# A recurrent kernel with three changes: a new beginning, a step tail in two parts of 64 columns, and a scaled copy issued one step later

## The chip, the core and the metric

The kernel runs on one core of one Trainium2 chip. The metric is device time in microseconds (us). Before the change the median of three runs is 1183.84 us (1182.33 to 1184.61). The engines are called by their short names: PE is TensorE, DVE is VectorE, ACT is ScalarE, POOL is GpSimd, SP is SyncE, which only issues DMAs here.

## What is computed

Two layers with a residual each, over x of shape (32, 512, 512): 32 sequences, 512 time steps, 512 features.

```python
# layer 0: a linear map, scaled by a condition y on both sides
ys = y / sqrt(512)
d = rsqrt(einsum('bi,io->bo', ys * ys, weight * weight) + 1e-8)
x = x + einsum('bsi,io->bso', x * ys[:, None, :], weight) * d[:, None, :]
# layer 1: a tanh recurrence over the 512 time steps, starting from h0 = cond
xw = einsum('ntd,dh->nth', x, Wx) + b
h_t = tanh(xw_t + h_{t-1} @ Wh)          # 512 times, one after the other
x = x + h
```

Only the product with Wh and the tanh behind it form a chain: step t+1 cannot begin before h of step t is there. All the rest can be computed ahead.

## The kernel before

The 512 time steps are cut into 32 blocks of 16 steps. A "window" n is the time in which the recurrence of block n runs. Beside it, the products of the next blocks are computed: y (the product with weight) for blocks n+1 and n+2, and xw (the product with Wx) for block n+1. These products run in 16-bit parts: each f32 operand is scaled by a power of two and split into a high and a low f16 part, and three f16 products stand for one f32 product. The recurrence itself (`chain`, L741 to L749) is an f32 product of 128 columns, and the first block's y and xw are plain f32 products.

Nothing schedules the work at run time. Each engine has one instruction queue that is written out by hand, and it takes its instructions strictly in that order; semaphores join the queues. In a window each engine goes through the 16 steps:

- PE: `chain(n, t)` (waits for h of the step before, `h_turned`), then six passes out of `fill(n)` (each pass is four matmuls of 512 columns, one per group of 32 columns of the array). 96 passes are to be done in a window, six in each of 16 steps. In the last window nothing is left to fill, and three passes are run only to keep the engine busy (`keep_warm`).
- DVE: adds xw to the product (L526), a maximum of one step's x for a later block (`max_step`, L434), waits for the tanh, transposes h into `h_t` (L533), and then one or two pieces of other work: `scale_y` (L507, writes yd), `turn_x` (L426), `turn_xwb` (L512), `turn_out` (L518), small steps of the power-of-two scale.
- ACT: `tanh` (L287), then at some steps a piece of other work. At steps 1, 3, 5 and 7 this is `x1_high` for c = 0, 1, 2, 3: two activations, `x1_hi` (the high part, L301) and `x1_s` (the scaled f32 copy, L303).
- POOL: a queue of additions and subtractions of 512 columns that is not tied to steps. In a window: `sum_out(n-1, 3)`, then for c = 0 and 1 `sum_x1` (L357, x1 = yd + x) and `x1_low` (L361, `x1_s` minus `x1_hi`), then `sum_out(n, 0)` (L378), then `sum_x1` and `x1_low` for c = 2 and 3, then `sum_out(n, 1)` and the work for block n+2 (L368, L373). In window 0 a `w_low` (L351, the low part of Wx) stands ahead of each `sum_x1`.

So c = 2 goes round like this: ACT writes `x1_s` of c = 1, POOL subtracts (L361), POOL adds up a piece of the output (L378), POOL makes x1 of c = 2 (L357), and ACT reads that (L301). In the trace `x_t<-yd,x_t` is `sum_x1`, `x_lo<-x_s,x_hi` is `x1_low`, `x_hi` and `x_s` are the two activations of `x1_high`.

The beginning (all that lies before the first addition of the recurrence) is written in order as well: x of block 0 arrives in one piece (4 DMAs, one per group of 32 partitions), is transposed and scaled (L426, L586), goes through 16 f32 passes of PE (L673; `y_ps` for c = 0 and 1, `xw_ps` for c = 2 and 3), and DVE finds meanwhile the maxima of the weights, from which the powers of two come (L592 to L635). Then ACT splits `weight` (L275, L283), DVE computes `ys_s` (L489), POOL and ACT make the operands of y for block 1 (L368, L293), ACT adds the bias to xw (L309). Wx is split on ACT within window 0.

Of the kernel before, what the change touches and what calls it, by code (L numbers as in the profile page):

```python
# [39 lines left out]
def build(nc, x, cond, w0, wx, wh, bias, out):  # L40
# [13 lines left out]
    with ExitStack() as ctx:  # L54
# [89 lines left out]
        wtop_step = sem("wtop_step")  # L144
        wtop_summed = sem("wtop_summed")
# [19 lines left out]
        xs0_done = sem("xs0_done")  # L165
        xs_scaled = sem("xs_scaled")
# [43 lines left out]
        def _(sp):  # L210
# [8 lines left out]
            def load_quarter(m, q, n, t):  # L219
# [3 lines left out]
                sp.wait_ge(h_turned, STEPS * n + t + 1)  # L223
# [614 lines left out]
```

## Time and profile before

| what | us |
|---|---|
| median of 3 runs | 1183.84 |
| the profiled execution: its time | 1184.04 |
| its span in the trace | 1182.0 |
| first addition of the recurrence (window 0 begins) | 56.72 |
| PE busy | 1144.7 (97% of the span) |
| DVE busy | 749.5 (63%) |
| ACT busy | 469.3 (40%) |
| POOL busy | 769.4 (65%) |

The chain of work that ended last is on PE for 91% of the span: `z` (the recurrence's product) 37%, `xw_ps` 27%, `y_ps` 27%. DVE has 3% of it, POOL 2%, ACT 1%. A busy share does not say that an engine works at its peak, so the time of a step is read from the start of one addition (L526) to the start of the next. "Idle before" in a row is the time for which the engine stood still just before that instruction, and the name behind the arrow is the instruction that released it.

### The profile page before, as it was taken

The numbers are of one execution on the slowest core, as the hardware profiler recorded it, in microseconds if no ns is written. First come the engines' busy times: TensorE is split into PE (matmuls) and PEld (weight loads), VectorE is DVE, ScalarE is ACT, GpSimd is POOL, SyncE is SP. The second block draws the span as 40 slices with busy tenths as digits, with TensorE's granted clock in tenths as the row PEclk, the third lists the DMA queues.
The fourth block names the chain that finished last, engine by engine and source line by source line (L and its number), as shares of the span: only waits on it lengthen the run. The fifth ranks groups of instructions, "written<-read, shape, count | busy, mean of one in ns | idle before, by whom it ended". The sixth has DMA issues, their size and how long they took to land.

```text
span 1182.0 us, 64016 instructions
## 1 busy us (share of the span) xinstructions
PE 1144.7 (97%) x28896; PEld 770.4 (65%) x28896; DVE 749.5 (63%) x2315; ACT 469.3 (40%) x1037; POOL 769.4 (65%) x636
## 2 busy tenths in 40 slices
PE   4889999999999999999999999999999999999986
PEld 1356666666666666666666666666666666666654
DVE  5556666666666666666666666666666666665443
ACT  1353444443444444343444344444434344433421
POOL 0576676776676776667677667677766767766721
PEclk9999999999999999999999999999999999999999
DMA  9312222222222222222222222222222222210111
GB/s 200 61 40 55 67 66 66 65 66 54 60 71 69 66 58 66 58 65 66 66 68 63 58 56 72 67 66 59 63 60 64 66 67 65 66 30 22 38 39 47
DMA packets 148890, 74.48 MB, mean 63 GB/s; under 512 B 15876, under 2 KB 147080, under 8 KB 148616
## 3 DMA queue, kind: packets, MB, share of 16 engines
q1 hardware_dynamic: 148040, 69.34, 24.4%
q8 instruction: 226, 3.70, 1.4%
q10 hardware_dynamic: 576, 1.05, 0.4%
q14 instruction: 48, 0.39, 0.1%
HBM read 36.77 MB, written 33.55 MB: 59 GB/s over the span
## 4 chain that ended last, share of the span: by engine, by line
PE 91%; DVE 3%; POOL 2%; issue 1%; ACT 1%; DMA 1%; SPq 0%; POOLq 0%; DVEq 0%
PE z L747 37%; PE xw_ps L673 27%; PE y_ps L673 27%; DMA x_in<-in_x_dram 1%; POOL xs L368 0%; POOL x_t L357 0%; POOL wx_lo L351 0%; DVE xmax L440 0%; DVE x_t L426 0%; ACT h_r L287 0%; DVE z L526 0%; DVE h_t L533 0%; ACT x_hi L301 0%; POOL o_t L378 0%; DVE xs L586 0%
## 5 line engine op out<-in xcount | busy, mean ns | idle before, releaser
L747 PE MATMUL z<-wh_sb,h_t 128*32 128x128 f32 x16384 | 542.3, 273 | 11.7 <-DVE h_t L533 11.7
L747 PEld LDWEIGHTS z<-wh_sb,h_t 128*32 128x32 f32 x16384 | 421.5, 109 | 162.9 <-DVE h_t L533 162.7
L287 ACT ACTIVATE h_r<-z 128x128 f32<-128x128 f32 x512 | 141.1, 276 | 621.3 <-DVE z L526 621.3
L526 DVE TENSOR_TENSOR z<-z,xwb 128x128 f32<-128x128 f32 x512 | 153.4, 300 | 304.4 <-PE z L747 304.4
L361 POOL TENSOR_TENSOR x_lo<-x_s,x_hi 128x512 f16<-128x512 f32 x124 | 144.1, 1162 | 179.3 <-ACT x_s L303 179.3
L378 POOL TENSOR_TENSOR o_t<-h_t,x_t 128x512 f32<-128x512 f32 x128 | 163.8, 1280 | 120.8 <-DVE h_t L533 96.0
L533 DVE STREAM_TRANSPOSE h_t<-h_r 128x128 f32<-128x128 f32 x512 | 159.6, 312 | 99.4 <-ACT h_r L287 99.4
L673 PE MATMUL y_ps<-xs_hi,w_hi 128*32 128x512 f16 x2176 | 211.2, 379 | 0.0
L673 PE MATMUL xw_ps<-x_hi,wx_lo 128*32 128x512 f16 x1984 | 197.9, 379 | 0.0
L673 PE MATMUL xw_ps<-x_hi,wx_hi 128*32 128x512 f16 x1984 | 197.9, 379 | 0.0
L673 PE MATMUL xw_ps<-x_lo,wx_hi 128*32 128x512 f16 x1984 | 197.9, 379 | 0.0
L673 PE MATMUL y_ps<-xs_lo,w_hi 128*32 128x512 f16 x1984 | 197.9, 379 | 0.0
L673 PE MATMUL y_ps<-xs_hi,w_lo 128*32 128x512 f16 x1984 | 197.8, 379 | 0.0
L357 POOL TENSOR_TENSOR x_t<-yd,x_t 128x512 f32<-128x512 f32 x124 | 158.8, 1280 | 57.3 <-DVE yd L507 57.3
L368 POOL TENSOR_TENSOR xs<-x_t,ys_s 128x512 f32<-128x512 f32 x124 | 158.6, 1289 | 6.7 <-DVE ys_s L489 1.8
L373 POOL TENSOR_TENSOR xs_lo<-xs,xs_hi 128x512 f16<-128x512 f32 x124 | 143.3, 1166 | 2.6
L434 DVE TENSOR_REDUCE xmax<-x_in 128x1 f32<-128x128 f32 x464 | 128.0, 276 | 0.9
L301 ACT ACTIVATE x_hi<-x_t,x_up 128x512 f16<-128x512 f32 x124 | 89.6, 722 | 46.9 <-POOL x_t L357 39.1
L314 ACT ACTIVATE xwb_t<-xw_ps,bias_t,xw_down 128x512 f32<-128x512 f32 x124 | 95.7, 772 | 0.0
L512 DVE STREAM_TRANSPOSE xwb<-xwb_t 128x512 f32<-128x512 f32 x128 | 85.7, 670 | 10.0 <-ACT xwb_t L309 10.0
L673 PEld LDWEIGHTS xw_ps<-x_lo,wx_hi 128*32 128x32 f16 x1984 | 58.0, 97 | 49.0
L673 PEld LDWEIGHTS y_ps<-xs_lo,w_hi 128*32 128x32 f16 x1984 | 58.0, 97 | 49.1
(78 smaller groups left out, 811.4 us busy)
## 6 DMA issues: line engine op xcount, KB each, us to landing
out_dram<-o_r SPq DMA_DIRECT2D x512, 64.0 KB, 1.8
x_in<-in_x_dram SPq DMA_DIRECT2D x448, 64.0 KB, 2.3
x_in<-in_x_dram SPq DMA_DIRECT2D x16, 256.0 KB, 9.5
w_sb<-in_L_cond_weight_dram ACTq DMA_DIRECT2D x4, 256.0 KB, 4.5
wx_sb<-in_L_cond_Wx_dram SPq DMA_DIRECT2D x4, 256.0 KB, 8.9
wh_sb<-in_L_cond_Wh_dram SPq DMA_DIRECT2D x4, 256.0 KB, 8.8
cond_r<-in_cond_dram SPq DMA_DIRECT2D x4, 16.0 KB, 3.7
bias_r<-in_L_cond_b_dram SPq DMA_DIRECT2D x1, 2.0 KB
```

Source lines behind the costliest of these rows:

```text
L287: nc.scalar.activation(h_r[:, t % 2], z[t % 2][:, 0:128], ACT.Tanh).then_inc(h_done, 1)
L314: nc.scalar.activation(xwb_t[:, c % 2], xw_ps[c % 3][:, :], ACT.Identity, bias=bias_t[:, c, 0:1], scale=xw_down[:, m % 2:m % 2 + 1]).then_ ...
L357: nc.gpsimd.tensor_tensor(x1_t[:, m % 2, c], yd[:, c % 2], x_t[:, m % 2, c], ALU.add).then_inc(x1_done, 1)
L361: nc.gpsimd.tensor_tensor(x1_lo[:, c], x1_s[:, c % 2], x1_hi[:, c], ALU.subtract).then_inc(x1_lo_done, 1)
L368: nc.gpsimd.tensor_tensor(xs[:, c % 2], x_t[:, m % 2, c], ys_s[:, c:c + 1, :].broadcast_to([128, STEPS, B]), ALU.mult).then_inc(xs_scaled, 1)
L373: nc.gpsimd.tensor_tensor(xs_lo[:, c], cols(xs[:, c % 2]), xs_hi[:, c], ALU.subtract).then_inc(xs_lo_done, 1)
L378: nc.gpsimd.tensor_tensor(o_t[:, q % 2].rearrange("p (t c b) -> p c t b", t=QT, c=NC), h_t[:, QT * q:QT * q + QT].rearrange("p t c b -> p ...
L434: nc.vector.tensor_reduce(xmax[:, t:t + 1], x_in[:, m % NX, t, :], AXIS.X, ALU.max, apply_absolute_value=True).then_inc(x_maxed, 1)
L526: nc.vector.tensor_tensor(z[t % 2][:, 0:128], z[t % 2][:, 0:128], xwb[:, n % 2, t], ALU.add).then_inc(z_summed, 1)
L533: nc.vector.transpose(h_t[:, t].rearrange("p c b -> p (c b)"), h_r[:, t % 2]).then_inc(h_turned, 1)
L673: mm = nc.tensor.matmul(ps[G * j:G * j + G, :], w[:, k, at:at + G], a, start=first, stop=last)
L747: mm = nc.tensor.matmul(z[t % 2][G * j:G * j + G, 0:128], h_t[:, (t - 1) % STEPS, k], wh_sb[:, k, 128 * j:128 * j + 128], start=(k == 0), ...
```

## The change

Three things are changed.

1. **The beginning.** x of block 0 comes in two halves of 8 steps, each with its own semaphore, and the f32 products of block 0 go half by half (256 columns instead of 512). Wx leaves the maxima that the first scales need; its maximum, transpose, power and scale come later, on their own semaphore (`wxtop_step`), with a second PE product (`w_sum`). The x1 sums of block 0 go from DVE (L624) to POOL (`sum_x1(0, c)`). The low part of `weight` goes from POOL (with a scaled f32 copy from ACT) to DVE, as one `scalar_tensor_tensor` each (`low_w0`). Wx is split by ACT before window 0 and no longer inside it; its four `w_low` stay on POOL inside window 0. The later DMAs wait for the earlier ones.
2. **The step tail.** The addition, the tanh and the transpose are each issued twice, for columns 0 to 63 and 64 to 127; the sum goes to an SBUF tile `z_s` and no longer back to PSUM. `chain` waits at k = 0 for the first part and at k = 2 for the second. `max_step` goes behind the transposes; in window 0 it is done two steps at a time, in the steps 8 to 15.
3. **The scaled copy.** `x1_s` (c) leaves `x1_high` at step 2c+1 and is issued at step 2c+2, behind that step's tanh.

```diff
@@ step tail, DVE
-                    nc.vector.tensor_tensor(z[t % 2][:, 0:128], z[t % 2][:, 0:128], xwb[:, n % 2, t],
-                                            ALU.add).then_inc(z_summed, 1)
-                    if live(far):
-                        max_step(far, t)
-                    dve.wait_ge(h_done, STEPS * n + t + 1)
+                    for part in range(PARTS):
+                        at = PW * part
+                        nc.vector.tensor_tensor(z_s[:, t % 2, at:at + PW], z[t % 2][:, at:at + PW],
+                                                xwb[:, n % 2, t, at:at + PW], ALU.add).then_inc(z_summed, 1)
...
+                    for part in range(PARTS):
+                        at = PW * part
+                        dve.wait_ge(h_done, PARTS * (STEPS * n + t) + part + 1)
+                        nc.vector.transpose(h_t[:, t, PC * part:PC * part + PC].rearrange("p c b -> p (c b)"),
+                                            h_r[:, t % 2, at:at + PW]).then_inc(h_turned, 1)
+                    if n > 0 and live(far):
+                        max_step(far, t)
@@ the recurrence's product, PE
-                pe.wait_ge(h_turned, STEPS * n + t + 1)
                 for k in range(NC):
+                    if k % PC == 0:
+                        pe.wait_ge(h_turned, PARTS * (STEPS * n + t) + k // PC + 1)
@@ tanh and the scaled copy, ACT
             def tanh(n, t):
-                act.wait_ge(z_summed, STEPS * n + t + 1)
-                nc.scalar.activation(h_r[:, t % 2], z[t % 2][:, 0:128], ACT.Tanh).then_inc(h_done, 1)
+                for part in range(PARTS):
+                    at = PW * part
+                    act.wait_ge(z_summed, PARTS * (STEPS * n + t) + part + 1)
+                    nc.scalar.activation(h_r[:, t % 2, at:at + PW], z_s[:, t % 2, at:at + PW],
+                                         ACT.Tanh).then_inc(h_done, 1)
...
+
+            def x1_scaled(m, c):
+                up = x1_up[:, m % 2:m % 2 + 1]
                 after(act, x1_lo_done, NC * (m - 1) + c - 1)
                 nc.scalar.activation(x1_s[:, c % 2], cols(x1_t[:, m % 2, c]), ACT.Copy, scale=up).then_inc(x1_s_done, 1)
...
-                    if n == 0 and t in (0, 2, 4, 6):
-                        split_w(1, wx_sb, wx_hi, t // 2, wx_hi_done, 0)
                     if live(nxt) and t in (1, 3, 5, 7):
                         x1_high(nxt, t // 2)
+                    if live(nxt) and t in (2, 4, 6, 8):
+                        x1_scaled(nxt, t // 2 - 1)
@@ beginning, ACT: order before window 0
+            xs_high(1, 0)
+            xs_high(1, 1)
+            add_bias(0, 0)
+            add_bias(0, 1)
+            xs_high(1, 2)
+            xs_high(1, 3)
+            for k in range(2):
+                high_w(2, wx_sb, wx_hi, k, wx_hi_done)
+                scaled_wx(k)
+            add_bias(0, 2)
+            for k in range(2, NC):
+                high_w(2, wx_sb, wx_hi, k, wx_hi_done)
+                scaled_wx(k)
+            add_bias(0, 3)
@@ beginning, POOL
-            for k in range(NC):
-                w_low(w0_hi, w0_lo, k, w0_hi_done, w0_lo_done)
+            for c in range(NC):
+                sum_x1(0, c)
@@ beginning, DVE
+            def low_w0(k):
+                dve.wait_ge(w0_hi_done, k + 1)
+                nc.vector.scalar_tensor_tensor(w0_lo[:, k], w0_sb[:, k], wup[:, 0:1], w0_hi[:, k],
+                                               ALU.mult, ALU.subtract).then_inc(w0_lo_done, 1)
@@ beginning, PE
+            for c in range(NC):
+                first_y(0, c)
+            first_y(1, 0)
+            pe.wait_ge(dem_step, 1)
+            w_sum(0, 2, wtop_step, 4)
+            for c in range(1, NC):
+                first_y(1, c)
+            first_xw = xw_chunks(0)
+            for _ in range(2):
+                next(first_xw)
             top_sum(1)
-            for _ in xw_chunks(0):
+            for _ in range(6):
+                next(first_xw)
+            pe.wait_ge(xheld_done, 1)
+            w_sum(2, 3, wxtop_step, 3)
```

On ACT, in window 1 from step 1 on, the queue before read as follows (`h_r` is a tanh, `x_hi` and `x_s` the high part and the scaled copy):

```order
L301 ACTIVATE x_hi<-x_t,x_up 128x512
L303 ACTIVATE x_s<-x_t,x_up 128x512
L287 ACTIVATE h_r<-z 128x128 x2
L301 ACTIVATE x_hi<-x_t,x_up 128x512
L303 ACTIVATE x_s<-x_t,x_up 128x512
L287 ACTIVATE h_r<-z 128x128 x2
L301 ACTIVATE x_hi<-x_t,x_up 128x512
```

The same place of the changed kernel, from the first `x_hi` of window 1 to the third (which is c = 2, at step 5):

```order
L321 ACTIVATE x_hi<-x_t,x_up 128x512
L306 ACTIVATE h_r<-z_s 128x64 x2
L326 ACTIVATE x_s<-x_t,x_up 128x512
L306 ACTIVATE h_r<-z_s 128x64 x2
L321 ACTIVATE x_hi<-x_t,x_up 128x512
L306 ACTIVATE h_r<-z_s 128x64 x2
L326 ACTIVATE x_s<-x_t,x_up 128x512
L306 ACTIVATE h_r<-z_s 128x64 x2
L321 ACTIVATE x_hi<-x_t,x_up 128x512
```

Each `x_s` now has a tanh (two halves) ahead of it that it did not have, and the tanh of the odd step no longer follows both activations but one.

On DVE, a window's steps 0 and 1 before (the step begins at `z`):

```order
L526 TENSOR_TENSOR z<-z,xwb 128x128
L434 TENSOR_REDUCE xmax<-x_in 128x1
L533 STREAM_TRANSPOSE h_t<-h_r 128x128
L507 TENSOR_TENSOR yd<-y_ps,dem_b 128x512
L453 STREAM_TRANSPOSE xtop_r<-xtop_c 128x32
L526 TENSOR_TENSOR z<-z,xwb 128x128
```

And the same steps on DVE in the changed kernel:

```order
L573 TENSOR_TENSOR z_s<-z,xwb 128x64 x2
L580 STREAM_TRANSPOSE h_t<-h_r 128x64 x2
L470 TENSOR_REDUCE xmax<-x_in 128x1
L552 TENSOR_TENSOR yd<-y_ps,dem_b 128x512
L496 STREAM_TRANSPOSE xtop_r<-xtop_c 128x32
L573 TENSOR_TENSOR z_s<-z,xwb 128x64 x2
```

The maximum has moved from the time of the tanh to behind the transposes, ahead of `yd`.

## Rows read from the trace of the kernel before

**Rows 1.** Timeline, DVE: windows 0, 1, 31 begin; last step. Start us, us, [idle<-releaser].

```profile
56.72 0.30 DVE L526 TENSOR_TENSOR z<-z,xwb 128x128 f32<-128x128 f32 x1 [2.03 <-PE z L747]
...
95.96 0.30 DVE L526 TENSOR_TENSOR z<-z,xwb 128x128 f32<-128x128 f32 x1 [0.57 <-PE z L747]
...
1142.97 0.30 DVE L526 TENSOR_TENSOR z<-z,xwb 128x128 f32<-128x128 f32 x1 [0.61 <-PE z L747]
...
1175.34 0.30 DVE L526 TENSOR_TENSOR z<-z,xwb 128x128 f32<-128x128 f32 x1 [0.61 <-PE z L747]
```

**Rows 2.** Timeline, DVE, window 10: additions of steps 5, 6 and 7.

```profile
420.99 0.30 DVE L526 TENSOR_TENSOR z<-z,xwb 128x128 f32<-128x128 f32 x1 [0.58 <-PE z L747]
...
423.16 0.30 DVE L526 TENSOR_TENSOR z<-z,xwb 128x128 f32<-128x128 f32 x1 [0.58 <-PE z L747]
...
425.53 0.30 DVE L526 TENSOR_TENSOR z<-z,xwb 128x128 f32<-128x128 f32 x1 [0.39 <-PE z L747]
```

**Rows 3.** Timeline, ACT, window 10, steps 3 to 6.

```profile
418.02 0.71 ACT L303 ACTIVATE x_s<-x_t,x_up 128x512 f32<-128x512 f32 x1
...
422.49 0.72 ACT L301 ACTIVATE x_hi<-x_t,x_up 128x512 f16<-128x512 f32 x1 [0.88 <-POOL x_t L357]
423.11 0.71 ACT L303 ACTIVATE x_s<-x_t,x_up 128x512 f32<-128x512 f32 x1
423.73 0.26 ACT L287 ACTIVATE h_r<-z 128x128 f32<-128x128 f32 x1
```

**Rows 4.** Timeline, POOL, window 10, steps 4 to 6.

```profile
418.80 1.17 POOL L361 TENSOR_TENSOR x_lo<-x_s,x_hi 128x512 f16<-128x512 f32 x1 [1.45 <-ACT x_s L303]
419.93 1.28 POOL L378 TENSOR_TENSOR o_t<-h_t,x_t 128x512 f32<-128x512 f32 x1
421.16 1.29 POOL L357 TENSOR_TENSOR x_t<-yd,x_t 128x512 f32<-128x512 f32 x1
```

**Rows 5.** Waits of the whole span: who for whom, total us, times, longest.

```profile
POOL x_lo L361 <- ACT x_s L303: 179.3, 124, 1.4
```

**Rows 6.** Timeline, window 31: from one tanh to the next addition.

```profile
1151.93 0.28 ACT L287 ACTIVATE h_r<-z 128x128 f32<-128x128 f32 x1 [1.88 <-DVE z L526]
1152.24 0.31 DVE L533 STREAM_TRANSPOSE h_t<-h_r 128x128 f32<-128x128 f32 x1 [0.34 <-ACT h_r L287]
...
1152.61 1.08 PE L747 MATMUL z<-wh_sb,h_t 128*32 128x128 f32 x32 [0.43 <-DVE h_t L533]
...
1153.76 0.30 DVE L526 TENSOR_TENSOR z<-z,xwb 128x128 f32<-128x128 f32 x1 [1.21 <-PE z L747]
```

**Rows 7.** Timeline, DVE, beginning: a transpose of 96 columns.

```profile
24.55 0.27 DVE L607 STREAM_TRANSPOSE wtop_r<-wtop_c 128x96 f32<-128x96 f32 x1
```

**Rows 8.** Timeline, beginning: weight lands, x lands, f32 products of block 0.

```profile
8.39 2.19 ACT L332 ACTIVATE w_sq<-w_sb 128x512 f32<-128x512 f32 x4 [6.17 <-DMA w_sb<-in_L_cond_weight_dram]
...
13.65 2.49 DVE L426 STREAM_TRANSPOSE x_t<-x_in 128x512 f32<-128x512 f32 x4 [5.86 <-DMA x_in<-in_x_dram]
...
16.92 9.18 PE L673 MATMUL y_ps<-xs,w_sb 128*32 128x512 f32 x64 [5.63 <-DVE xs L586]
...
25.95 7.04 PE L673 MATMUL xw_ps<-xs,w_sb 128*32 128x512 f32 x64
```

**Rows 9.** Timeline, beginning, DVE and POOL before and behind `ys_s`.

```profile
31.29 0.69 DVE L624 TENSOR_TENSOR x_t<-yd,x_t 128x512 f32<-128x512 f32 x1
...
38.23 0.29 DVE L489 TENSOR_SCALAR ys_s<-ys_n,x_up 128x128 f32<-128x128 f32 x1
...
38.67 2.96 POOL L368 TENSOR_TENSOR xs<-x_t,ys_s 128x512 f32<-128x512 f32 x2 [1.83 <-DVE ys_s L489]
...
39.16 1.33 DVE L624 TENSOR_TENSOR x_t<-yd,x_t 128x512 f32<-128x512 f32 x1
```

**Rows 10.** Timeline, ACT, beginning: last operand of block 1, last bias.

```profile
46.59 0.63 ACT L293 ACTIVATE xs_hi<-xs 128x512 f16<-128x512 f32 x1 [1.82 <-POOL xs L368]
...
53.25 0.69 ACT L309 ACTIVATE xwb_t<-xw_ps,bias_t 128x512 f32<-128x512 f32 x1 [3.93 <-PE xw_ps L673]
```

More of the change, by code:

```diff
@@ L165, in build @@
         xs0_done = sem("xs0_done")
+        x_half = [sem(f"x_half{i}") for i in range(2)]
         xs_scaled = sem("xs_scaled")
@@ new lines, in scale_x0, with top_w @@
+            def scale_x0(half, c):
+                if c == 0:
+                    dve.wait_ge(x_turned, 2 * half + 2)
+                at = HALF * half
+                nc.vector.tensor_tensor(xs0[:, c, at:at + HALF], x_t[:, 0, c, at:at + HALF],
+                                        ys[:, c:c + 1, :].broadcast_to([128, HALF, B]),
+                                        ALU.mult).then_inc(xs0_done, 1)
+            def top_w(w, w_sb, w_in, step):
+                dve.wait_ge(w_in, NJ * DMA)
+                nc.vector.tensor_reduce(wtop_c[:, w, 0:1], w_sb[:, :, :], AXIS.XY, ALU.max,
+                                        apply_absolute_value=True).then_inc(step, 1)
@@ L588, in _ @@
+            scale_y(0, 0)
+            low_w0(0)
+            scale_y(0, 1)
+            low_w0(1)
+            max_block(1)
+            scale_y(0, 2)
+            top_fold(1)
+            low_w0(2)
+            top_spread(1)
+            scale_y(0, 3)
+            top_done(1)
+            low_w0(3)
+            turn_x(1, 0)
+            turn_x(1, 1)
+            top_hold(1)
+            turn_x(1, 2)
+            top_power(1)
+            turn_x(1, 3)
+            x1_up_of(1)
             dve.wait_ge(bias_in, DMA)
@@ L660, in _ @@
+            w_held(2, 3, wxtop_step, 2)
+            w_power(2, 3, wxtop_step, 4)
+            w_up(2, 3, wxtop_step, 5)
+            turn_xwb(0, 0)
+            turn_xwb(0, 1)
+            max_block(2)
             xw_down_of(1)
+            turn_xwb(0, 2)
             top_fold(2)
-            for c in range(NC):
-                turn_xwb(0, c)
+            turn_xwb(0, 3)
             for n in range(NB):
@@ L701, in y_chunk, with first_y @@
                 mm.then_inc(y_done, 1)
-                if m > 0:
-                    yield
+                yield
+            def first_y(half, c):
+                ps, at = xw_ps[c - 1] if c >= 2 else y_ps[c], HALF * half
+                for k in range(NC):
+                    pe.wait_ge(xs0_done, NC * half + k + 1)
+                    mm = tile(ps[:, at * B:(at + HALF) * B], w0_sb, cols(xs0[:, k, at:at + HALF]), c, k,
+                              k == 0, k == NC - 1)
+                if half == 1:
+                    mm.then_inc(y_done, 1)
             XW_PARTS = [(0, 0), (0, 1), (1, 0), (1, 1), (0, 2), (1, 2), (2, 0), (2, 1), (0, 3), (1, 3), (2, 2), (2, 3),
```

235 lines of the change are left out of this document (119 added, 116 removed).

## The prediction

> **What bounds the kernel now.** I read the page first: PE holds nine tenths of the chain that ended last. A busy PE says little, so I took next the timeline of DVE, from addition to addition. It cuts the span into pieces [rows 1]: 56.72 us until window 0 begins; 95.96 - 56.72 = 39.24 for window 0; (1142.97 - 95.96) / 30 = 34.90 for each of the windows 1 to 30; 1175.34 - 1142.97 = 32.37 for the last 15 steps; and 6.66 of tail up to the span of 1182.0.
>
> In a window of 34.90 nearly every step takes 2.17, as from 420.99 to 423.16 [rows 2]. There the six passes and the recurrence's product end just when h is ready. One step is longer, the same in all windows: from step 6 to step 7, 425.53 - 423.16 = 2.37 [rows 2]. Why is seen on ACT [rows 3]: at step 5 the high part of c = 2 waited 0.88 for POOL's x1, started at 422.49, the scaled copy followed at 423.11, and tanh 6, wanted at 423.16 + 0.33 = 423.49, started at 423.73. The 0.33 is the distance from addition to tanh in the last window (1151.93 - 1151.60, the 1151.60 being 2.16 before the next addition) [rows 6].
>
> In the last window PE has spare time, and the loop of the recurrence alone sets the step [rows 6]: tanh 0.33 behind the addition, transpose 0.31 later, PE 0.37 later, next addition 1.15 later, in sum 2.16. So the loop is as long as PE's own work for a step. A shorter loop is worth nothing in windows 1 to 29, but a late tanh is paid at once.
>
> **The tail in two parts.** A transpose of 96 columns takes 0.27 [rows 7] and one of 128 columns 0.31 [rows 6], so 64 columns cost about 0.23, that is 0.08 less. The same slope, a little flatter, gives 0.06 less for the addition and 0.05 less for the tanh. The first part then reaches PE 0.19 earlier; the second follows about 0.15 behind, and PE needs it only after half of its product (1.08 / 2 = 0.54), so it is hidden. The loop becomes 2.16 - 0.19 = 1.97. Bounds for the saving: 0 (three small instructions as dear as large ones) and 0.45 (half of 0.30 + 0.28 + 0.31). I take 0.19, nearest to the rows. It counts where the loop sets the step: 15 steps of window 31 and the last 2 of window 30, 17 x 0.19 = -3.2. Elsewhere PE's 2.17 covers it. DVE's two added instructions and the maximum that now delays `yd` by some 0.2 lie in its idle time of 0.58 before each addition [rows 2].
>
> ACT's tanh reads SBUF instead of PSUM and is issued twice. The Trainium skill, "VectorE: DVE Perf Modes", section "The TRN2 errata — SBUF-src ops pay a fixed extra latency per instruction", says that VectorE and ScalarE pay a fixed extra latency per instruction when they read SBUF, and gives ScalarE 224 cycles plus the columns from SBUF against 172 from PSUM. By that the tanh would be 52 cycles longer, about 0.04 us as an estimate, and 17 steps would save 2.5 us instead of 3.2. The rows show the fixed part (0.27 for 96 columns, 0.31 for 128), not the difference between the two sources.
>
> **The scaled copy one step later.** This is the term that decides. It removes the copy ahead of tanh 6. But POOL works strictly in order and its `x_lo` waits for that copy each time (124 waits of 179.3 / 124 = 1.45) [rows 5]. So I follow c = 1 and c = 2 in a steady window, in us after its first addition (410.13 in window 10, so addition 4 is at 8.69 and addition 6 at 13.03).
> - Before: copy of c = 1 at 418.02 [rows 3], that is 7.89; POOL's `x_lo` 8.67, the output sum 9.80, x1 of c = 2 at 11.03 [rows 4], high part at 12.36 [rows 3].
> - After: the copy of c = 1 stands behind both tanhs of step 4. Addition 8.69, first tanh at 0.27 behind it, second at about 0.41, copy at 0.54 behind it: 9.23. It takes 0.71 and POOL starts 0.07 later, at 10.01. From there POOL's own distances hold: 1.13 to the output sum, 1.23 to x1 of c = 2 [rows 4], and that ends 1.29 later at 13.66. The high part starts at 13.70 and lets the next activation go 0.62 later (423.11 - 422.49) [rows 3], at 14.32.
> - The tanh of step 6 is wanted at 13.03 + 0.27 = 13.30. It is queued behind that high part, so it starts 1.02 late, 1.29 behind its addition. Behind it in ACT's queue are only its second half and copies; who waits are DVE's transpose and PE. From the first tanh to the next addition it is now 1.97 - 0.27 = 1.70, so this step takes 1.29 + 1.70 = 2.99.
> Before it took 2.37. The change costs 0.62 in each of windows 1 to 30: +18.6. The other places hold: the high part of c = 1 lets tanh 4 go at about 8.71 (wanted 8.96), that of c = 3 lets tanh 8 go just as it is wanted. The second has no margin, so bounds for a window are -0.20 (the copy gone, nothing late instead) and +1.0 (both late).
>
> **Window 0.** Four steps are long there, 39.24 - 34.7 = 4.5 in all, since POOL has a low part of Wx (as long as an `x_lo`, 1.13 [rows 4]) ahead of each x1. ACT's part of that leaves, POOL's stays. Followed in the same way, tanh 4 is late by 0.9, tanh 6 by 2.3 and tanh 8 by 1.1, which less the shorter loop costs 0.7 + 2.1 + 0.9, and the first step saves 0.2: 34.7 + 3.7 - 0.2 = 38.2, so -1.0. Bounds: -4.5 and +2.
>
> **The beginning.** Weight lands by 8.39 and x by 13.65 [rows 8]. With x in halves the first lands between the two, near 11. DVE takes the maximum of `weight` first (8.4 to 10.6, one DVE operation of 2048 columns at the rate of the 2.49 for four transposes of 512 [rows 8]), then two transposes and the first of the scalings, so PE starts near 12.3 instead of 16.92. The first 64 records took 9.18 and the next 64 7.04 [rows 8]: PE runs the first ones slowly, which costs 2.1, and I keep that. 20 half groups of 7.04 / 16 = 0.44 lie before the sum of the weights' maxima: 12.3 + 2.1 + 8.8 = 23.2. From there DVE has some 11.6 us of work until `ys_s`: four `yd` and four low parts at 0.65, one maximum 2.2, four transposes 2.5, and small ones. The low parts read two SBUF tiles while POOL adds. The row for that is `x_t<-yd,x_t` on DVE at 39.16: 1.33 instead of the 0.69 of the same addition at 31.29, beside POOL's 2.96 for two additions that take 1.28 each [rows 9]. So 2 us more: `ys_s` near 36.5, against 38.23.
>
> The Trainium skill, "SBUF — State Buffer", section "🔬 SBUF: two separate sides", has the pair of ports that VectorE and GpSimd share as an exclusive lock, held for the whole instruction. The trace agrees: 1.33 is one peer's time plus the rest of POOL's addition. By the lock each low part waits for a whole addition in the worst case, 4 x 1.28.
>
> From `ys_s` to the last high part of block 1's operands it is 46.59 - 38.23 = 8.36 [rows 9, 10], so 44.9. ACT then does eight activations for Wx and one bias (9 x 0.62 + 0.53 = 6.1), the last bias takes 0.69 [rows 10], the transpose about 0.65: window 0 begins at 52.2, against 56.72. PE's own path (16 f32 groups, with a wait for Wx's maximum) ends within a us of that. -4.5, bounds -7 and 0.
>
> **The sum.** -4.5 - 1.0 + 18.6 - 3.2 = +9.9 on the profiled 1184.04, which lies 0.2 above the median of 1183.84. I forecast 1193.5.
>
> **Rivals.**
> 1. Faster: POOL's round does not reach tanh 6. For it: POOL stands idle 1.45 before each `x_lo` [rows 5], so there is slack if yd or the copy comes earlier than I think. Against: POOL's four instructions of rows 4 run back to back with only one gap, and the copy moves 1.3 later, which nothing gives back. Then every window loses its 0.20 and window 0 most of its 4.5: -4.5 - 4 - 6 - 3.2 = -17.7, 1166. Chance 0.13.
> 2. Much slower: PE pays for the second wait inside its product in every step, say 0.03, the difference between loop and PE work being only 0.01. 512 x 0.03 = 15 more: 1209. Against: the last steps of a window carry satisfied waits at every pass and take 2.17 too. Decides from 0.01 per step on. Chance 0.07.
> 3. The beginning gives nothing (the halves land late, or the ports cost more), and the rest is as forecast: 1198. Chance 0.12.
> My forecast (0.68) has its own range of 1187 to 1201.
>
> What a measurement of this kernel can tell from no change is about 0.2%, 2.4 us. Faster than that: 0.14 (rival 1 and a corner of the forecast's low side). Within: 0.05. Slower: 0.81. The range of 1184 to 1202 leaves out rival 1 and most of rival 2.
>
> **What would show it.** On ACT, the high part of c = 2 starts about 13.7 us into each window and tanh 6 about 1.3 behind its addition; step 6 to 7 takes near 3.0 and all others 2.17; POOL's `x_lo` of c = 1 starts at about 10.0. In window 31 a step takes 1.97. Window 0 begins near 52. It would be wrong if tanh 6 started 0.27 behind its addition, or if plain steps took more than 2.18.

## The result and the profile after

The changed kernel takes 1206.26 us (median of 4 runs, 1206.12 to 1206.69), against 1183.82 (1182.33 to 1184.61) for the kernel before on the same chip: a ratio of 1.0192 with a 95% interval of 1.0174 to 1.0209. The prediction said slower, and it is slower, but by 22.4 us and not by 9.9, and outside the range of 1184 to 1202.

The page of the kernel after, parts 1 and 4:

```profile
PE 1151.8 (96%) x29028; PEld 812.9 (67%) x29028; DVE 837.8 (70%) x3340; ACT 535.4 (44%) x1545; POOL 768.0 (64%) x636
...
PE 61%; POOL 16%; DVE 8%; issue 7%; ACT 6%; DMA 0%; POOLq 0%; ACTq 0%; DVEq 0%
```

PE held 91% of the chain before. Now POOL has 16%, DVE 8%, issue 7% and ACT 6%, so the end is set in part by a round over three other engines. Busy shares hardly show it: PE is at 96% instead of 97%, POOL at 64% instead of 65%, and DVE's rise from 63% to 70% looks harmless.

Cut from addition to addition, as in [rows 1], the span goes as follows (the differences add up to the 22.5 by which the span of 1204.5 is longer than 1182.0, but for roundings):

| piece | before | after | difference | foretold |
|---|---|---|---|---|
| until window 0 begins | 56.72 | 51.77 | -4.95 | -4.5 |
| window 0 | 39.24 | 38.71 | -0.5 | -1.0 |
| windows 1 to 29, each | 34.90 | 35.93 (window 1: 35.84) | +1.03, in all +29.8 | +0.62, in all +18.0 |
| window 30 | 34.90 | 35.22 | +0.3 | +0.2 (0.62 less 2 x 0.19) |
| last 15 steps | 32.37 | 30.22 | -2.15 | -2.85 |
| tail | 6.66 | 6.60 | -0.1 | 0 |

One row of the table is badly off. Window 10, steps 6 to 8, on DVE after the change (a timeline: start us, us, engine, line, operation, [idle before <- releaser]):

```profile
426.83 0.35 DVE L573 TENSOR_TENSOR z_s<-z,xwb 128x64 f32<-128x64 f32 x2 [0.41 <-PE z L836]
428.43 0.39 DVE L580 STREAM_TRANSPOSE h_t<-h_r 128x64 f32<-128x64 f32 x2 [1.25 <-ACT h_r L306]
...
428.91 0.68 DVE L552 TENSOR_TENSOR yd<-y_ps,dem_b 128x512 f32<-128x512 f32 x1
429.51 0.97 DVE L534 TENSOR_SCALAR ys_s<-ys_n,x_up 128x128 f32<-128x128 f32 x1
430.40 0.34 DVE L573 TENSOR_TENSOR z_s<-z,xwb 128x64 f32<-128x64 f32 x2
...
432.38 0.36 DVE L573 TENSOR_TENSOR z_s<-z,xwb 128x64 f32<-128x64 f32 x2
```

From addition 6 to 7 it is 430.40 - 426.83 = 3.57, where [rows 2] had 2.37 and the forecast 2.99. The next step takes 1.98, since PE had got ahead. All other steps take 2.17 to 2.19 as before. Look at the last bracket: addition 7 has none. DVE did not wait for PE's product there; it was itself busy, with a `ys_s` of 0.97.

ACT and POOL at the same place, which answer to [rows 3] and [rows 4]:

```profile
427.53 0.72 ACT L321 ACTIVATE x_hi<-x_t,x_up 128x512 f16<-128x512 f32 x1 [2.21 <-POOL x_t L390]
428.15 0.39 ACT L306 ACTIVATE h_r<-z_s 128x64 f32<-128x64 f32 x2
428.45 0.71 ACT L326 ACTIVATE x_s<-x_t,x_up 128x512 f32<-128x512 f32 x1
```

```profile
423.84 1.17 POOL L394 TENSOR_TENSOR x_lo<-x_s,x_hi 128x512 f16<-128x512 f32 x1 [1.94 <-ACT x_s L326]
...
426.21 1.29 POOL L390 TENSOR_TENSOR x_t<-yd,x_t 128x512 f32<-128x512 f32 x1
429.23 1.16 POOL L394 TENSOR_TENSOR x_lo<-x_s,x_hi 128x512 f16<-128x512 f32 x1 [1.74 <-ACT x_s L326]
```

Counted from the window's first addition at 413.79, the round runs as foretold: `x_lo` of c = 1 at 10.05 (foretold 10.01), the high part of c = 2 at 13.74 (13.70), tanh 6 at 428.15, that is 1.32 behind its addition (1.29). What the forecast did not have is the last row. POOL's `x_lo` of c = 2 begins at 429.23 and ends at 430.39, and DVE's `ys_s`, which takes 0.24 to 0.27 alone, ends with it: 429.51 + 0.97 = 430.48, the addition starting at 430.40.

The two met in the kernel before as well, at the very end of the subtraction. DVE, then POOL, in its window 10:

```profile
424.82 0.32 DVE L489 TENSOR_SCALAR ys_s<-ys_n,x_up 128x128 f32<-128x128 f32 x1
```

```profile
423.90 1.16 POOL L361 TENSOR_TENSOR x_lo<-x_s,x_hi 128x512 f16<-128x512 f32 x1 [1.45 <-ACT x_s L303]
```

There `ys_s` ends at 425.14, 0.08 behind POOL's 425.06, and that cost nothing, since addition 7 waited for PE anyway. After the change it ends 0.08 behind POOL's subtraction in each of 30 windows, as it did before; what is new is how much of the subtraction is still to come when `ys_s` is issued.

Two windows are natural experiments in the same trace. Window 29 has no maximum left to do, so DVE is earlier there; DVE, then POOL:

```profile
1111.48 0.65 DVE L552 TENSOR_TENSOR yd<-y_ps,dem_b 128x512 f32<-128x512 f32 x1
1112.05 1.16 DVE L534 TENSOR_SCALAR ys_s<-ys_n,x_up 128x128 f32<-128x128 f32 x1
1113.13 0.34 DVE L573 TENSOR_TENSOR z_s<-z,xwb 128x64 f32<-128x64 f32 x2
```

```profile
1111.97 1.16 POOL L394 TENSOR_TENSOR x_lo<-x_s,x_hi 128x512 f16<-128x512 f32 x1 [1.74 <-ACT x_s L326]
```

DVE reached `ys_s` earlier and it took longer, 1.16. Again addition 7 starts (1113.13) when POOL's 1111.97 + 1.16 = 1113.13 is over, and the step is 3.56. So it is not DVE's amount of work that sets the time but the end of POOL's subtraction. Window 30 has no `ys_s`:

```profile
1145.47 0.36 DVE L573 TENSOR_TENSOR z_s<-z,xwb 128x64 f32<-128x64 f32 x2 [1.23 <-PE z L836]
...
1148.51 0.35 DVE L573 TENSOR_TENSOR z_s<-z,xwb 128x64 f32<-128x64 f32 x2 [0.48 <-PE z L836]
```

Here addition 7 has waited 0.48 for PE, and the step is 3.04, the forecast's 2.99 nearly.

The waits of the span, in the row that answers to [rows 5] (total us, times, longest):

```profile
POOL x_lo L394 <- ACT x_s L326: 258.9, 124, 2.8
```

POOL stands 258.9 us for the copies, before 179.3.

The last window answers to [rows 6] and shows the split tail alone (DVE, steps of 2.00 and 2.07):

```profile
1181.79 0.36 DVE L573 TENSOR_TENSOR z_s<-z,xwb 128x64 f32<-128x64 f32 x2 [1.06 <-PE z L836]
1182.34 0.39 DVE L580 STREAM_TRANSPOSE h_t<-h_r 128x64 f32<-128x64 f32 x2 [0.19 <-ACT h_r L306]
1183.79 0.36 DVE L573 TENSOR_TENSOR z_s<-z,xwb 128x64 f32<-128x64 f32 x2 [1.06 <-PE z L836]
1184.41 0.37 DVE L580 STREAM_TRANSPOSE h_t<-h_r 128x64 f32<-128x64 f32 x2 [0.26 <-ACT h_r L306]
...
1185.86 0.35 DVE L573 TENSOR_TENSOR z_s<-z,xwb 128x64 f32<-128x64 f32 x2 [0.48 <-PE z L836]
```

The transpose starts 0.55 behind the addition, where [rows 6] had 0.33 + 0.31 = 0.64. In every fourth step it is 0.62; the transpose has a second semaphore to wait for there (`o_summed`), and experiment 8 below is on that.

The beginning, DVE and PE, which answer to [rows 8] and [rows 9]:

```profile
23.04 0.16 DVE L658 TENSOR_SCALAR wheld<-sum_ps 128x2 f32<-128x2 f32 x1 [4.88 <-PE sum_ps L891]
...
35.12 0.25 DVE L534 TENSOR_SCALAR ys_s<-ys_n,x_up 128x128 f32<-128x128 f32 x1
...
51.77 0.35 DVE L573 TENSOR_TENSOR z_s<-z,xwb 128x64 f32<-128x64 f32 x2 [0.46 <-PE z L836]
```

```profile
12.22 5.50 PE L760 MATMUL y_ps<-xs,w_sb 128*32 128x256 f32 x64 [1.19 <-DVE xs L637]
```

PE starts at 12.22 (foretold 12.3), the sum's result is used at 23.04 (23.2), `ys_s` comes at 35.12 (36.5), window 0 at 51.77 (52.2). The last bracket says that the first addition waited 0.46 for PE's product.

### The profile page after: what moved, and what is told of

Same layout as the page of the kernel before. It is cut to its first block, busy times and chain, and to the rows that moved or that the text cites. A ratio compares the mean times of both kernels' runs of the same rounds, so it can differ in the third digit from the quotient of the medians.

```text
span 1204.5 us, 65818 instructions
## 1 busy us (share of the span) xinstructions
PE 1151.8 (96%) x29028; PEld 812.9 (67%) x29028; DVE 837.8 (70%) x3340; ACT 535.4 (44%) x1545; POOL 768.0 (64%) x636
## 4 chain that ended last, share of the span: by engine, by line
PE 61%; POOL 16%; DVE 8%; issue 7%; ACT 6%; DMA 0%; POOLq 0%; ACTq 0%; DVEq 0%
PE z L836 26%; PE xw_ps L760 21%; PE y_ps L760 14%; POOL x_t L390 7%; POOL x_lo L394 6%; POOL o_t L411 3%; ACT h_r L306 2%; DVE ys_s L534 2%; ACT x_hi L321 2%; ACT x_s L326 2%; DVE h_t L580 2%; DVE yd L552 2%; DVE z_s L573 1%; DVE xmax L470 1%; DMA w_sb<-in_L_cond_weight_dram 0%
## 5 line engine op out<-in xcount | busy, mean ns | idle before, releaser
L836 PEld LDWEIGHTS z<-wh_sb,h_t 128*32 128x32 f32 x16384 | 458.7, 110 | 153.1 <-DVE h_t L580 94.1
L306 ACT ACTIVATE h_r<-z_s 128x64 f32<-128x64 f32 x1024 | 206.0, 249 | 499.0 <-DVE z_s L573 495.9
L573 DVE TENSOR_TENSOR z_s<-z,xwb 128x64 f32<-128x64 f32 x1024 | 181.9, 219 | 200.4 <-PE z L836 197.5
L394 POOL TENSOR_TENSOR x_lo<-x_s,x_hi 128x512 f16<-128x512 f32 x124 | 144.7, 1167 | 258.9 <-ACT x_s L326 258.9
L580 DVE STREAM_TRANSPOSE h_t<-h_r 128x64 f32<-128x64 f32 x1024 | 197.9, 232 | 142.4 <-ACT h_r L306 142.4
L390 POOL TENSOR_TENSOR x_t<-yd,x_t 128x512 f32<-128x512 f32 x128 | 165.9, 1297 | 82.9 <-DVE yd L552 82.9
L470 DVE TENSOR_REDUCE xmax<-x_in 128x1 f32<-128x128 f32 x448 | 109.7, 245 | 0.0
L557 DVE STREAM_TRANSPOSE xwb<-xwb_t 128x512 f32<-128x512 f32 x128 | 89.3, 698 | 5.9 <-ACT xwb_t L332 5.9
```

What stands on the lines that cost most here:

```text
L306: nc.scalar.activation(h_r[:, t % 2, at:at + PW], z_s[:, t % 2, at:at + PW], ACT.Tanh).then_inc(h_done, 1)
L390: nc.gpsimd.tensor_tensor(x1_t[:, m % 2, c], yd[:, c % 2], x_t[:, m % 2, c], ALU.add).then_inc(x1_done, 1)
L394: nc.gpsimd.tensor_tensor(x1_lo[:, c], x1_s[:, c % 2], x1_hi[:, c], ALU.subtract).then_inc(x1_lo_done, 1)
L470: nc.vector.tensor_reduce(xmax[:, t:t + 1], x_in[:, m % NX, t, :], AXIS.X, ALU.max, apply_absolute_value=True).then_inc(x_maxed, 1)
L573: nc.vector.tensor_tensor(z_s[:, t % 2, at:at + PW], z[t % 2][:, at:at + PW], xwb[:, n % 2, t, at:at + PW], ALU.add).then_inc(z_summed, 1)
L580: nc.vector.transpose(h_t[:, t, PC * part:PC * part + PC].rearrange("p c b -> p (c b)"), h_r[:, t % 2, at:at + PW]).then_inc(h_turned, 1)
```

## The experiments

Of the names in the expectations, "part 1" is the new beginning, "part 2" the tail in two parts, "part 3" the late scaled copy.

**1. Part 3 undone.** In the changed kernel the copy goes back to where it was.

```diff
                     if live(nxt) and t in (1, 3, 5, 7):
                         x1_high(nxt, t // 2)
+                        x1_scaled(nxt, t // 2)
-                    if live(nxt) and t in (2, 4, 6, 8):
-                        x1_scaled(nxt, t // 2 - 1)
```

> The changed kernel with part 3 alone undone: the scaled copy of x1 stands right behind the high part again, at steps 1, 3, 5, 7. Theory A (POOL's round and the port): all of the loss is made by the later copy, which moves POOL's x1 of c = 2 behind the time at which tanh 6 is wanted, and POOL's x_lo onto DVE's ys_s. With the copy back the step from 6 to 7 falls from 3.57 to 2.25 to 2.35, windows 1 to 29 from 35.93 to 34.8 to 34.9, and the whole to 1170 to 1175. Theory B (the split tail costs: two more instructions, a second wait in PE's product, the maximum ahead of yd): the window stays above 35.4 and the time above 1190.

1177.5 (1176.6 to 1177.7), ratio 0.9942 (0.9927 to 0.9956). So part 3 costs 1206.3 - 1177.5 = 28.8 us, more than the whole loss, and parts 1 and 2 gain 6.3. That is less than expected: windows take 35.00 and the step 6 to 7 takes 2.45, not 2.25 to 2.35. In windows 29 and 30, which have no maximum, the same step takes 2.26 and 2.28. So the maximum, moved behind the transposes, costs 0.19 a window here.

It does so through POOL, not at addition 7 itself. In window 10: `yd` of step 0 and additions 6 and 7 on DVE, tanh 6 on ACT, the product on PE:

```profile
404.56 0.68 DVE L551 TENSOR_TENSOR yd<-y_ps,dem_b 128x512 f32<-128x512 f32 x1
...
416.52 0.36 DVE L572 TENSOR_TENSOR z_s<-z,xwb 128x64 f32<-128x64 f32 x2 [0.41 <-PE z L835]
...
418.97 0.36 DVE L572 TENSOR_TENSOR z_s<-z,xwb 128x64 f32<-128x64 f32 x2
```

```profile
417.25 0.39 ACT L306 ACTIVATE h_r<-z_s 128x64 f32<-128x64 f32 x2
```

```profile
417.82 1.08 PE L835 MATMUL z<-wh_sb,h_t 128*32 128x128 f32 x32
```

and in window 29, the same `yd` and tanh 6:

```profile
1069.40 0.65 DVE L551 TENSOR_TENSOR yd<-y_ps,dem_b 128x512 f32<-128x512 f32 x1
```

```profile
1082.06 0.38 ACT L306 ACTIVATE h_r<-z_s 128x64 f32<-128x64 f32 x2
```

Window 10 begins at 403.49 and window 29 at 1068.49, so with the maximum ahead of it `yd` starts 1.07 into the window instead of 0.91. POOL waits for `yd` before x1 of c = 0 and of c = 1, so its whole round moves, the high part of c = 2 from 12.33 to 12.52, and tanh 6 starts 0.73 behind its addition instead of 0.54. From that tanh to addition 7 it is 1.72 in both: PE's product ends at 417.82 + 1.08 = 418.90 and the addition follows at 418.97.

**2. Part 3 alone, on the kernel before.** `x1_s` leaves `x1_high` and is issued behind the tanh of step 2c+2.

```diff
                     tanh(n, t)
+                    if live(nxt) and t in (2, 4, 6, 8):
+                        x1_scaled(nxt, t // 2 - 1)
```

> The kernel before with part 3 alone: the scaled copy one step later, tail and beginning untouched. Theory A: tanh 6 starts 1.3 to 1.4 behind its addition, the step from 6 to 7 grows from 2.37 to 3.2 to 3.5 (the upper end if ys_s on DVE waits for POOL's x_lo), windows grow by 0.9 to 1.1, window 0 by some us: 1213 to 1223, slower than the changed kernel. Theory B (the split tail makes the loss): within 5 us of the kernel before.

1213.2, ratio 1.0248 (1.0232 to 1.0263): +29.4, nearly the 28.8 of experiment 1 again, with no other part of the change there. Windows take 35.90, step 6 to 7 takes 3.37, and in window 30, without a `ys_s`, 3.05. DVE and POOL at step 6:

```profile
539.29 0.30 DVE L531 TENSOR_TENSOR z<-z,xwb 128x128 f32<-128x128 f32 x1 [0.59 <-PE z L752]
...
541.66 1.08 DVE L494 TENSOR_SCALAR ys_s<-ys_n,x_up 128x128 f32<-128x128 f32 x1
542.66 0.29 DVE L531 TENSOR_TENSOR z<-z,xwb 128x128 f32<-128x128 f32 x1
```

```profile
541.50 1.16 POOL L366 TENSOR_TENSOR x_lo<-x_s,x_hi 128x512 f16<-128x512 f32 x1 [1.61 <-ACT x_s L306]
```

The same picture: `ys_s` of 1.08, and the addition at 542.66, which is 541.50 + 1.16.

**3. `ys_s` one step later.** If POOL's subtraction hurts only through `ys_s`, moving that to step 7, behind `turn_x`, must bring the 3.57 to 3.04 and leave the rest of part 3's cost.

```diff
-                        if t == 6:
-                            ys_scale(ahead)
                         if t == 7:
+                            ys_scale(ahead)
                             dem_scale(ahead)
```

> The changed kernel with one DVE instruction moved: ys_scale of the block after next at step 7 instead of step 6, where POOL stands idle. Theory A (the step from 6 to 7 is 3.57 and not 3.04 because ys_s on DVE waits for POOL's x_lo, as it shows 0.97 there instead of 0.3): the step falls to 3.04 and the next rises from 1.98 to 2.17, windows 1 to 29 fall from 35.93 to 35.58, and the whole by 10 to 1195 to 1198. Theory B (0.97 is only a record, the addition waits for something else): 1206 as before.

1196.5 (1195.3 to 1197.1), ratio 1.0106 (1.0091 to 1.0121): 9.8 us less than the changed kernel. Windows take 35.59 instead of 35.93, step 6 to 7 takes 3.04 and the one behind it 2.17.

```profile
423.46 0.36 DVE L573 TENSOR_TENSOR z_s<-z,xwb 128x64 f32<-128x64 f32 x2 [0.41 <-PE z L835]
...
426.50 0.36 DVE L573 TENSOR_TENSOR z_s<-z,xwb 128x64 f32<-128x64 f32 x2 [0.29 <-PE z L835]
...
428.15 0.24 DVE L534 TENSOR_SCALAR ys_s<-ys_n,x_up 128x128 f32<-128x128 f32 x1
```

Addition 7 waits for PE again, and `ys_s` takes 0.24. This kernel behaves as the prediction had described, and its time is 3.0 above the 1193.5.

**4. Two of the four copies back.** The late copy hurts through c = 1, whose `x_lo` stands ahead of x1 of c = 2 on POOL. So the copies of c = 0 and 1 return to their places, and those of c = 2 and 3 stay late, which is to free tanh 6.

```diff
                     if live(nxt) and t in (1, 3, 5, 7):
                         x1_high(nxt, t // 2)
+                        if t < 4:
+                            x1_scaled(nxt, t // 2)
-                    if live(nxt) and t in (2, 4, 6, 8):
+                    if live(nxt) and t in (6, 8):
```

> The changed kernel with the copies of c = 0 and 1 back beside their high parts, those of c = 2 and 3 still one step later. Theory A (POOL's round): only the copies of c = 0 and 1 lie on the round that ends at the high part of c = 2, so tanh 6 starts 0.25 to 0.3 behind its addition, on time; the copy of c = 2 still sets POOL's x_lo beside DVE's ys_s, so the step from 6 to 7 is 2.4 to 2.6 and the next 1.98 to 2.17: windows 34.85 to 35.1, 1170 to 1177. Theory C (any late copy makes tanh 6 late): step 6 to 7 above 2.9.

1173.2, ratio 0.9912 (0.9896 to 0.9929). Windows take 34.89: the step 6 to 7 is still 2.52 but the next 1.98, and in window 30 no step is over 2.17. Tanh 6 starts 0.26 behind its addition, so it is no longer late. What is left of the long step is `ys_s` beside POOL's subtraction, which in window 10 lasts from 416.57 to 417.73:

```profile
416.84 0.98 DVE L536 TENSOR_SCALAR ys_s<-ys_n,x_up 128x128 f32<-128x128 f32 x1
417.74 0.34 DVE L575 TENSOR_TENSOR z_s<-z,xwb 128x64 f32<-128x64 f32 x2
```

Both copies went back together, so which of the two matters more was not taken apart.

**5. Both remedies, and the low parts of Wx ahead of window 0.** Experiments 3 and 4 together, and POOL's four `w_low` of Wx go from window 0 to before it.

```diff
+            for c in range(NC):
+                w_low(wx_hi, wx_lo, c, wx_hi_done, wx_lo_done)
...
-                    if n == 0:
-                        w_low(wx_hi, wx_lo, c, wx_hi_done, wx_lo_done)
```

> The changed kernel with three edits that follow from theory A: the copies of c = 0 and 1 back, ys_scale at step 7, and the four low parts of Wx on POOL before window 0 instead of inside it. No step should then be long: windows 1 to 29 at 34.71, window 0 at 34.7 to 35.5 after a beginning of 51 to 52, the last 15 steps 30.2: 1165 to 1169, faster than both kernels. If a late POOL were not the cause in window 0, that window would stay at 37 or more.

1166.3 (1166.0 to 1166.7), ratio 0.9852 (0.9838 to 0.9867): faster than both kernels. Window 0 begins at 51.74 and takes 34.88, the others 34.72 (window 1 34.62, window 30 34.35), and none has a long step. The page:

```profile
PE 1138.5 (98%) x29028; PEld 822.7 (71%) x29028; DVE 818.4 (70%) x3340; ACT 538.0 (46%) x1545; POOL 768.6 (66%) x636
...
PE 95%; DVE 2%; issue 1%; DMA 1%; ACT 0%; POOLq 0%; ACTq 0%; POOL 0%; DVEq 0%
```

POOL has gone from the chain, with as much busy time as before. ACT at steps 5 and 6 in this kernel, in window 11, whose addition 6 is at 446.74:

```profile
446.23 0.72 ACT L321 ACTIVATE x_hi<-x_t,x_up 128x512 f16<-128x512 f32 x1 [0.99 <-POOL x_t L392]
447.00 0.40 ACT L306 ACTIVATE h_r<-z_s 128x64 f32<-128x64 f32 x2
447.31 0.71 ACT L326 ACTIVATE x_s<-x_t,x_up 128x512 f32<-128x512 f32 x1
```

The high part lets go and the tanh follows on time, 0.26 behind its addition; the copy, which in [rows 3] stood ahead of the tanh, comes behind it. That is the gain that part 3 can bring, once its first two copies don't move: experiment 4 is some 4 us faster than experiment 1, where no copy is late, even with `ys_s` still in the subtraction's way.

**6. Part 2 alone, on the kernel before.** The split addition, tanh and transpose, with the maximum behind the transposes (in window 0 too) and the wait for `o_summed` ahead of the one for the tanh; else the diff is that of the change.

> The kernel before with part 2 alone: the step tail in two parts and the maximum behind the transposes, in all windows. Theory A: the step from 6 to 7 falls from 2.37 to about 2.27, plain steps stay 2.17, steps of window 31 fall from 2.16 to 2.0, 1175 to 1180 in all. Theory B: plain steps above 2.18, 1190 or more.

1184.1, ratio 1.0002 (0.9991 to 1.0013): neither theory's number. The last 15 steps take 30.22, so the 2.15 are there. But the windows take 35.00 instead of 34.90, with 2.45 at step 6 to 7. Window 29, without the maximum, takes 34.83 (2.27). Tanh 6 starts 0.73 behind its addition in window 10 and 0.55 in window 29, the two numbers of experiment 1 again. So the split gains 0.08 at that step and the maximum, by way of `yd` and POOL, takes 0.18 there, and over 28 windows the 0.10 that is lost nearly cancels what the last steps gain.

**7. Part 1 alone.** The changed kernel with part 3 undone and the tail in one part.

```diff
-PARTS = 2
+PARTS = 1
```

> The changed kernel with one part instead of two in the step tail (addition, tanh and transpose of 128 columns again; the sum still goes to SBUF and the maximum still stands behind the transpose) and with the scaled copy back beside the high part: so nearly the new beginning alone. Theory A: window 0 begins at 51.8 as in the changed kernel and lasts 37 to 38.5, windows 1 to 30 take 34.9 as before, the last 15 steps 32.4: 1176 to 1179. Theory B (the beginning disturbs what follows): windows above 35.2.

1198.5, ratio 1.0121 (1.0105 to 1.0136), 20 us above what was expected, though window 0 begins at 50.95. The gain of the beginning is there. The loss is in the windows, mostly 35.54 each, and in an unlooked-for pattern: plain steps take 2.18 to 2.19 and every fourth 2.25, and the last 15 steps take 33.01 instead of 32.37. In every fourth window (4, 8, up to 28) the first step is longer still, 2.61, and the window takes 35.90; the transpose waits 0.80 there. This kernel differs from the one before in more than the beginning: the sum goes to SBUF, and the order of two waits and the maximum's place are the new ones. The transposes of the last window, one in a fourth step and the next:

```profile
1157.53 0.31 DVE L579 STREAM_TRANSPOSE h_t<-h_r 128x128 f32<-128x128 f32 x1 [0.45 <-ACT h_r L306]
...
1159.71 0.31 DVE L579 STREAM_TRANSPOSE h_t<-h_r 128x128 f32<-128x128 f32 x1 [0.38 <-ACT h_r L306]
```

**8. The order of two waits.** Experiment 7's kernel, with the wait for `o_summed` (an output sum that POOL did in the window before or early in this one, so satisfied long ago) behind the one for the tanh.

```diff
-                    if t % QT == 0:
-                        after(dve, o_summed, NQ * n + t // QT + 1 - NQ)
...
                         dve.wait_ge(h_done, PARTS * (STEPS * n + t) + part + 1)
+                        if t % QT == 0 and part == 0:
+                            after(dve, o_summed, NQ * n + t // QT + 1 - NQ)
```

> The run with nearly the new beginning alone (one part in the tail, sum to SBUF) took 1198.5, its steps 2.18 and every fourth 2.25. Here the one thing changed is that every fourth transpose waits first for h and then for the output sum, as the kernel before has it, not the other way round. Theory D (a satisfied second wait ahead of the one for h delays the transpose by 0.07): every step 2.18 to 2.19, windows fall by about 0.28, the whole by 9 to 1188 to 1191. Theory E (the fourth step is long because the output sum comes late): no difference.

1189.0, ratio 1.0044 (1.0029 to 1.0059): 9.5 us less. The fourth steps take 2.18 like the others, the long first steps of every fourth window are gone too (7 x 0.36 = 2.5 of the 9.5), and windows take 35.33. Why those seven steps were longer than the other fourth steps stays open. The kernel before has the waits in this order.

**9. And the sum back in PSUM.**

```diff
-nc.scalar.activation(h_r[:, t % 2, at:at + PW], z_s[:, t % 2, at:at + PW],
+nc.scalar.activation(h_r[:, t % 2, at:at + PW], z[t % 2][:, at:at + PW],
...
-nc.vector.tensor_tensor(z_s[:, t % 2, at:at + PW], z[t % 2][:, at:at + PW],
+nc.vector.tensor_tensor(z[t % 2][:, at:at + PW], z[t % 2][:, at:at + PW],
```

> The run before (nearly the new beginning alone, the waits in the old order, 1189.0, steps of 2.18) with the sum written back to PSUM and read from there by the tanh, as in the kernel before. Theory F (the tanh costs about 0.03 more when it reads SBUF, 0.31 against 0.28, and with one part in the tail that lifts the loop from 2.16 to 2.18 above PE's 2.17): tanh 0.28, plain steps 2.17, windows 34.95 to 35.05 (the maximum behind the transpose still costs 0.1 at step 6), 1179 to 1182. Theory G (the maximum's new place or something else in the beginning makes 2.18): 1188 to 1190.

1182.0, ratio 0.9984 (0.9974 to 0.9993): 7.0 us less again, plain steps 2.17. Windows take 35.10, but window 29, without the maximum, 34.91: the 0.19 of experiment 1 is here too, with a tail in one part. The tanh in this kernel, with the shortest, median and longest in ns behind its count:

```profile
L306 ACT ACTIVATE h_r<-z x512: 252/277/279, 51.5 to 1173.7; 128x128 f32<-128x128 f32 x171
```

and in experiment 8's, where it reads the sum from SBUF:

```profile
L306 ACT ACTIVATE h_r<-z_s x512: 293/310/313, 50.9 to 1180.7; 128x128 f32<-128x128 f32 x171
```

## Where the prediction was right and where it failed

**The round of c = 1 and 2: right in time and size.** The high part of c = 2, tanh 6 and, where nothing else interferes (window 30, experiment 3), the step of 3.04 are within 0.05 of the forecast. Rival 1 is out: the round reaches tanh 6. Rival 2 is out: plain steps take 2.17 with the second wait inside the product.

**What stands behind the late tanh: the step that failed.** The prediction wrote that those who wait behind tanh 6 are "DVE's transpose and PE", and computed the next addition as 1.70 behind the tanh, the loop's own length. It took DVE's other work of step 6 as hidden. But the late copy moves POOL's `x_lo` of c = 2 too, to 429.23, and DVE issues `ys_s` at 429.51; `ys_s` does not get done until POOL's instruction has ended: 0.97 instead of 0.27. So the term of +0.62 per window measures +1.03 in the windows that have a `ys_s`, beyond its own bound of +1.0. Most of the excess is this meeting: experiment 3, which moves one instruction of 0.24, takes 0.34 of the 0.41 away from each window, 9.8 us in all. The other 0.07 is the late tanh itself, 0.69 instead of 0.62 a window (a step of 3.04 and not 2.99, over one that was 2.35 in most windows and not 2.37). That the addition waits for POOL's end, and not for the amount of DVE's work, is shown by window 29, where it stays with POOL's end though DVE is earlier; by window 30, which has no `ys_s` and a step of 3.04; and by experiments 3 and 4.

The prediction had the means. The Trainium skill, "SBUF — State Buffer", section "🔬 SBUF: two separate sides", has the ports that VectorE and GpSimd share as an exclusive lock; it was weighed for the beginning and not for step 6. In rows: `ys_s` has its source and its result in SBUF, and it ends 0.08 behind POOL's instruction in windows 10 and 29, which agrees with a lock held for the whole instruction. The `yd` ahead of it (source `y_ps`, in PSUM) overlaps the same subtraction from 429.23 on and takes its usual 0.68, in window 29 0.65, and POOL's subtraction keeps its 1.16. The beginning of the kernel before shows the same for an instruction of the size of `ys_s`, while POOL's second product runs until 38.67 + 2.96 = 41.63:

```profile
40.41 1.30 DVE L495 TENSOR_SCALAR dem_b<-dem_n,xp 128x128 f32<-128x128 f32 x1
```

It ends at 41.71, 0.08 behind POOL. In the changed kernel's beginning it was POOL that paid:

```profile
24.73 1.72 POOL L390 TENSOR_TENSOR x_t<-yd,x_t 128x512 f32<-128x512 f32 x1 [24.29 <-DVE yd L552]
```

That addition takes 1.72 instead of 1.28, beside a low part that DVE had begun at 24.57. The four low parts take 0.74, 0.74, 0.74 and 0.97 against the 0.65 of the forecast, at most 0.6 us more in all and not the 2 us put there: `ys_s` came at 35.12 instead of 36.5.

**DVE's two added instructions and the maximum "lie in its idle time": wrong where a late copy does not hide it.** The delay of `yd` does not lengthen a step on DVE, but POOL's x1 sums wait for `yd`, and through POOL's round tanh 6 starts 0.19 later (experiments 1, 6 and 9). In the changed kernel that is hidden: there the late copies set POOL's `x_lo` (of c = 0), which starts 5.69 into window 10 and into window 29 alike, and tanh 6 is 1.32 behind its addition in both. So it was no part of the 0.41 a window. It would have been 5 us in a forecast for a kernel without part 3.

**The tail: right mechanism, 0.7 too much.** 2.00 per plain step, not 1.97, and 2.07 in every fourth. The average saving is 2.15 / 15 = 0.14, within the bounds, not 0.19. The fourths are worth 4 x 0.07 = 0.3 of the 0.7.

**The beginning and window 0: right in their sums, with luck in the terms.** They measured -4.95 and -0.5 against -4.5 and -1.0. In the beginning `ys_s` came 1.4 earlier than forecast, but window 0 only 0.4, in part because its first addition then waited 0.46 for PE. In window 0 the forecast had the steps behind additions 4, 6 and 8 longer by 0.7, 2.1 and 0.9 and the first shorter by 0.2. Measured were 2.90, 4.85 and 2.38, which is 0.7, 2.7 and 0.2 more than 2.17, another 0.2 each at step 7 and at the last step, and nothing gained at the first. POOL's `w_low` did stay. With them gone and the two remedies in, experiment 5 has no long step there: 38.71 falls to 34.88. Rival 3 is out.

**The sum.** Its 9.9 on the median of 1183.84 makes 1193.7, and the forecast said 1193.5. In the beginning 23.2 + 11.6 + 2 is 36.8, and the forecast said 36.5. And the addition of 1.33 at 39.16, which it read as one addition plus the rest of POOL's product, would by that be 0.78 + 0.69 = 1.47: POOL's first product ends at 39.94. None of the three matters for the result.

**Still open.** In the last 15 steps, where the loop alone sets the time, a tanh longer by 0.033 makes a step 0.024 longer (32.74 in experiment 8, 32.38 in experiment 9); in plain steps of 2.18 against PE's 2.17 it is 0.01. The differences between these three numbers were not taken apart. And whether the maximum ahead of the transposes would give experiment 5's kernel anything was not tried; it has no late tanh left.

## What to carry to other kernels

When an instruction is put later on one in-order queue, write down the new times of everything that moves with it on the other engines, and lay these beside what each engine does at that time, not only beside the wait in question: here the second move, a subtraction on POOL that met a small instruction on DVE, cost half as much again as the first (0.34 us a window on top of 0.69). Idle time on an engine hides added work only for that engine: whoever waits for what stands behind it in its queue gets it later, as POOL did here with `yd`. A copy that keeps a tanh waiting may be moved behind it only if nobody on the round back to that tanh needs the copy: of the four here two could be moved. With that, and with the small instruction out of the subtraction's way, the change turned from 22 us slower to 18 us faster (some 2 of it from window 0, which took 37.07 in experiment 4 and 34.88 in experiment 5).

## What the runs showed of the hardware

- A satisfied wait ahead of the one that counts costs 0.07 us on a transpose on the path: idle for the tanh 0.45 instead of 0.38, every fourth step 2.25 instead of 2.18. Over the kernel it is 9.5 us, with the seven longer first steps (experiments 7 and 8). Behind it, it costs nothing that can be seen.
- A tanh of 128 columns takes 310 ns from SBUF and 277 from PSUM (experiments 8 and 9). The estimate of 0.04 that the prediction drew from the Trainium skill, "VectorE: DVE Perf Modes", section "The TRN2 errata — SBUF-src ops pay a fixed extra latency per instruction", stands against 0.033 measured. With a tail in one part the way through SBUF costs 7.0 us (the addition that writes there is no slower, 0.292 against 0.299). With two parts plain steps take 2.17, so PE's work seems to cover it there; no run has two parts and the sum in PSUM.
- Two halves of 64 columns run behind each other in little more than one whole: 0.36 for the additions, 0.40 for the tanhs, 0.39 for the transposes, where one of 128 columns took 0.30, 0.28 (from PSUM; 0.31 from SBUF) and 0.31 [rows 6].
- An instruction of DVE of 0.24 to 0.32 with source and result in SBUF, issued while POOL's subtraction still has more than its own length to run, ends 0.08 us behind it: 30 windows of 30 in the changed kernel and in experiments 2 and 4, where it takes 0.97 to 1.17.
